# A scan kernel whose sum over the state is made by transposes that accumulate in PSUM, with y and z turned to tokens on the partitions

### Which function is being tuned?

```python
xz = h @ in_proj_w                       # 128 -> 512
x, z = jnp.split(xz, 2, axis=-1)         # 256 inner channels each
...
def step(hstate, ins):
    x_t, dt_t, B_t, C_t = ins
    dA = jnp.exp(dt_t[..., None] * A)
    hstate = hstate * dA + (dt_t * x_t)[..., None] * B_t[:, None, :]
    y_t = jnp.einsum('bdn,bn->bd', hstate, C_t)      # the sum over the state
    return (hstate, y_t)
...
y = jnp.swapaxes(ys, 0, 1) + x * D_skip
y = y * jax.nn.silu(z)
mamba_out = y @ out_proj_w
hidden = residual + mamba_out
```

### Which lines change?

`y` is held with tokens on the partitions. `sum_state` no longer multiplies by the identity with 512 columns: it sends each 128 x 128 block of `hc` through a TensorE transpose that accumulates in PSUM, eight blocks a state step. The product with D, which starts each sum, is made block by block in the new layout, and so is z in the input projection. After the gate, `c_yt` turns y back by eight transposes into two PSUM banks, ScalarE copies them to `yt`, and the output projection reads those. At step 2 the order on TensorE becomes: turn y back, start the next sum, sum one state entry, output projection. ScalarE's copies stand first in its step 2. The rotation of the `CW` banks has two uses more.

```diff
-        C_FREED = [("c_sq", 1, 1), ("c_ln", 1, 1)]
+        C_FREED = [("yt_ready", H, 1), ("yt_ready", H, 2), ("c_sq", 1, 1), ("c_ln", 1, 1)]
...
+        def y_block(t, h):
+            return Y[t // 2][:, (t % 2) * DI + h * P:(t % 2) * DI + (h + 1) * P]
...
-            def a_in(j, first):
+            def a_in_x(j):
                 pe.wait_ge(s["a_hn"], j + 1)
-                for h in range(2):
-                    c = h if first == A_X else 2 + h
-                    mm(a_take(first + h, j)[:, :], w_in[:, c * P:(c + 1) * P], hn, start=True, stop=True)\
+                for h in range(H):
+                    mm(a_take(A_X + h, j)[:, :], w_in[:, h * P:(h + 1) * P], hn, start=True, stop=True)\
                         .then_inc(s[f"a{h}_full"], 1)
+            def a_in_z(j):
+                for k in range(2):
+                    w = a_take(A_Z + k, j)
+                    for t in (2 * k, 2 * k + 1):
+                        last = mm(w[:, (t % 2) * DI:(t % 2 + 1) * DI], hn[:, t * P:(t + 1) * P], w_in[:, DI:2 * DI],
+                                  start=True, stop=True)
+                    last.then_inc(s[f"a{k}_full"], 1)
...
+            def c_yt(j):
+                pe.wait_ge(s["yg_ready"], j + 1)
+                for h in range(H):
+                    w = c_take(C_YT + h, j)
+                    for t in range(TG):
+                        last = pe.transpose(w[:, t * P:(t + 1) * P],
+                                            yg[:, t // 2, (t % 2) * DI + h * P:(t % 2) * DI + (h + 1) * P], ident[:, :])
+                    last.then_inc(s[f"c{h}_full"], 1)
             def c_out(j, q):
-                pe.wait_ge(s["yg_ready"], j + 1)
+                pe.wait_ge(s["yt_ready"], H * (j + 1))
...
             def start_y(g, q):
-                for h in range(H):
-                    mm(Y[h][:, :], d_diag[:, h, :], xs_[:, q, h, :], start=True, stop=False)
+                for t in range(TG):
+                    for h in range(H):
+                        mm(y_block(t, h), xs_[:, q, h, t * P:(t + 1) * P], d_diag[:, h, :],
+                           start=(t % 2 == 0 and h == 0), stop=False, skip_group_check=True)
             def sum_state(g, n):
                 pe.wait_ge(s["hc_done"], g * NS + n + 1)
-                for h in range(H):
-                    last = mm(Y[h][:, :], ident[:, :], hc[:, n % RING_P, h, :], start=False, stop=(n == NS - 1))
+                for t in range(TG):
+                    for h in range(H):
+                        last = mm(y_block(t, h), hc[:, n % RING_P, h, t * P:(t + 1) * P], ident[:, :], is_transpose=True,
+                                  start=False, stop=(n == NS - 1), skip_group_check=True)
                 last.then_inc(s["nsum_done"], 1)
...
                 elif n == 2:
-                    c(c_out, qa)
+                    c(c_yt)
                     if has_scan:
                         start_y(g, q)
-                    total(2), a(a_xnt)
+                    total(2), c(c_out, qa), a(a_xnt)
...
-                    a(a_in, A_X), c(c_dense, 0, 0), c(c_dense, 1, 0), a(a_in, A_Z), total(2)
+                    a(a_in_x), c(c_dense, 0, 0), c(c_dense, 1, 0), a(a_in_z), total(2)
...
+            def c_yt(j):          # ScalarE
+                for h in range(H):
+                    filled(act, "c", C_FREED, C_YT + h, j)
+                    f(yt[:, h, :], CW[h][:, :], ACT.Copy).then_inc(s["yt_ready"], 1)
...
-                    a(normalised, xn, mv_a, rstd_a, "a", "a_xn"), da(4), c(c_hid)
+                    c(c_yt), a(normalised, xn, mv_a, rstd_a, "a", "a_xn"), da(4), c(c_hid)
...
-                for h in range(H):
-                    last = dve.tensor_tensor(yt[:, h, :], Y[h][:, :], zs[:, q, h, :], ALU.mult)
+                for k in range(2):
+                    last = dve.tensor_tensor(yg[:, k, :], Y[k][:, :], zs[:, q, k, :], ALU.mult)
```

More of the change, by code:

```diff
@@ L82, in build @@
             "bc_rows_out", *(f"bc_in{r}" for r in range(RING_C)), "da_ready", "bx_done", "h_done", "hc_done", "nsum_done",
-            "c_dve", "c_act", "yg_ready", "hid_ready", "c_sq", "c_ln", "c_rms", "c_hn", "c_silu", "c_prod",
+            "c_dve", "c_act", "yg_ready", "yt_ready", "hid_ready", "c_sq", "c_ln", "c_rms", "c_hn", "c_silu", "c_prod",
             "c_scaled", "x2_ready", "c_mv", "c_rstd", "c_shift", "c_n2", "c_h2t", "c_h2tok", "c_eq", "c_onehot",
@@ L165, in build @@
         prod_c = sb("prod_c", [P, FC, GT])
-        yt = prod_c[:, 0:H, :]
+        yt, yg = prod_c[:, 0:H, :], prod_c[:, H:FC, :]
         wmod = prod_c[:, :, :].rearrange("p c t -> p (c t)")[:, 0:6 * D]
@@ L244, in build @@
         A_XNT, A_SSQ, A_X, A_Z, A_PROJ, A_DTT, A_DT = 0, 1, 2, 4, 6, 7, 8
-        C_OUT, C_SSQ, C_FFN, C_DOWN, C_OGT, C_N2T, C_BACK, C_LOGIT, C_RANK, C_SHARED_FFN, C_SHARED = (
-            0, 1, 2, 10, 11, 12, 13, 14, 15, 16, 24)
+        C_YT, C_OUT, C_SSQ, C_FFN, C_DOWN, C_OGT, C_N2T, C_BACK, C_LOGIT, C_RANK, C_SHARED_FFN, C_SHARED = (
+            0, 2, 3, 4, 12, 13, 14, 15, 16, 17, 18, 26)
+        def y_block(t, h):
+            return Y[t // 2][:, (t % 2) * DI + h * P:(t % 2) * DI + (h + 1) * P]
         def chained(eng, name, per_group):
```

### Where does the old version spend its time?

One profiled execution on the slowest core, in us unless ns is written; L12 is line 12 of the kernel. 1 busy time (PEld: TensorE's weight loads), 2 busy tenths in 40 slices (PEclk: granted clock), 3 DMA queues, 4 the chain that ended last, 5 costly groups with the idle time before them and its releaser, 6 DMA issues.

```text
span 1044.7 us, 10482 instructions
## 1 busy us (share of the span) xinstructions
PE 785.6 (75%) x2407; PEld 380.9 (36%) x2408; DVE 736.8 (71%) x992; ACT 472.4 (45%) x844; POOL 397.4 (38%) x275
## 2 busy tenths in 40 slices
PE   4547588878876887788678768877877657988992
PEld 3223233333433333333333333333333324555551
DVE  4269997878888788888588898878784242444445
ACT  1557636546563656466356636563442312222220
POOL 2015552454335444534344354445434041323231
PEclk9859979898998999998979899989889777999996
DMA  7044442323333323323232323334355001101105
GB/s 199 0 104 115 130 122 80 104 67 105 90 94 90 101 79 94 112 71 103 71 101 79 99 89 106 78 89 111 95 171 164 1 26 38 35 30 35 35 25 169
DMA packets 68145, 91.59 MB, mean 88 GB/s; under 512 B 7104, under 2 KB 30992, under 8 KB 68112
## 3 DMA queue, kind: packets, MB, share of 16 engines
q1 hardware_dynamic: 65552, 85.98, 29.7%
q0 software_dynamic: 2560, 5.27, 1.4%
HBM read 82.81 MB, written 8.41 MB: 87 GB/s over the span
## 4 chain that ended last, share of the span: by engine, by line
PE 49%; DVE 21%; ACT 13%; issue 13%; DMA 1%; SPq 1%; POOL 1%; DVEq 1%; ACTq 0%; POOLq 0%
PE bank L596 10%; PE bank L668 9%; PE bank L745 7%; DVE hs L1255 6%; DVE bx L1246 5%; ACT da L955 5%; PE bank L759 4%; PE bank L654 3%; PE bank L611 3%; PE bank L586 2%; DVE prod_c L1173 2%; PE bx L752 2%; PE bank L564 1%; DVE a_or_experts L1125 1%; ACT act_c L917 1%
## 5 line engine op out<-in xcount | busy, mean ns | idle before, releaser
L453 POOL TENSOR_TENSOR hc<-hs,bcs 128x1024 f32<-128x1024 f32 x128 | 300.9, 2351 | 448.6 <-DVE bx L1246 448.4
L668 PE MATMUL bank<-hc,ident 128*128 128x512 f32 x512 | 268.8, 656 | 48.4 <-POOL hc L453 48.2
L1255 DVE TENSOR_TENSOR_SCAN hs<-da,bx 128x1024 f32<-128x1024 f32 x128 | 292.6, 2286 | 6.0
L955 ACT ACTIVATE da<-dt,neg_a 128x510 f32<-128x510 f32 x256 | 165.0, 708 | 14.1 <-DVE hs L1255 10.4
L668 PEld LDWEIGHTS bank<-hc,ident 128*128 128x128 f32 x512 | 102.8, 209 | 185.8 <-issue 112.7
L1246 DVE TENSOR_TENSOR bx<-keep,bcs 128x1024 f32<-128x1024 f32 x128 | 157.3, 1229 | 10.1 <-issue 6.5
L1173 DVE TENSOR_TENSOR prod_c<-act_c,bank 128x512 f32<-128x512 f32 x64 | 43.5, 679 | 60.7 <-PE bank L596 54.0
L917 ACT ACTIVATE act_c<-bank 128x512 f32<-128x512 f32 x64 | 38.2, 598 | 97.3 <-PE bank L596 97.2
L498 POOL DMA_INDIRECT ys_rows<-hs,row_idx x40 | 39.1, 977 | 112.1 <-ACT number L1028 87.0
L1353 DVE COPY da<-bx 128x512 f32<-128x512 f32 x40 | 27.7, 692 | 58.0 <-PE bx L752 57.9
L1027 ACT ACTIVATE hs<-bx 128x128 f32<-128x128 f32 x40 | 11.1, 278 | 111.9 <-PE bx L741 111.9
(11 more groups left out here) (213 smaller groups left out, 1039.4 us busy)
## 6 DMA issues: line engine op xcount, KB each, us to landing
bcs<-bc_rows SPq DMA_DIRECT2D x128, 512.0 KB, 4.7
a_or_experts<-in_L_ffn_W SPq DMA_DIRECT2D x16, 256.0 KB, 5.9
hs<-xs_rows SPq DMA_DIRECT2D x40, 64.5 KB, 1.8
x_all<-in_L_attn_hidden_states SPq DMA_DIRECT2D x8, 256.0 KB, 5.2
bcs<-in_L_ffn_W SPq DMA_DIRECT2D x8, 256.0 KB, 4.3
keep<-ys_rows SPq DMA_DIRECT2D x8, 256.0 KB, 4.7
out<-x_all SPq DMA_DIRECT2D x8, 256.0 KB, 3.5
ys_rows<-hs,row_idx POOLq DMA_INDIRECT x40, 2.2
```

The costliest lines, as they stand in the source:

```text
L453: pool.tensor_tensor(hc[:, n % RING_P], hs[:, n % RING_H], bcs[:, n % RING_C, 1].unsqueeze(1).broadcast_to([P, H, GT]), ALU.mult)\
L668: last = mm(Y[h][:, :], ident[:, :], hc[:, n % RING_P, h, :], start=False, stop=(n == NS - 1))
L955: last = f(da[:, n % RING_A, h, :, 1:S], dt[:, q, h, :].rearrange("p (b t) -> p b t", b=GB)[:, :, 1:S], ACT.Exp, scale=neg_a[:, h, n:n + 1])
L1255: dve.tensor_tensor_scan(hs[:, n % RING_H].rearrange("p h t -> p (h t)"), da[:, n % RING_A].rearrange("p h b t -> p (h b t)"), bx[:, :], 0 ...
```

### What were the times without the change?

| | |
|---|---|
| time, median of 3 runs | 1045.85 us (1042.82 to 1048.48) |
| the profiled execution: time / span | 1046.69 us / 1044.7 us |
| mean granted TensorE clock | 0.895 of full speed |
| busy: TensorE matmul, VectorE, ScalarE, GpSimd | 785.6, 736.8, 472.4, 397.4 us |

### What was expected?

In the scan stage no engine is full; TensorE, VectorE and ScalarE take turns on a chain through each group. The sum was 1046 - 45 + 30 = 1031 us, predicted as 1030 us, range 1000 to 1065 us.

### What happened to the run time?

The kernel now needs 0.9% more time.

The changed kernel takes 1056.48 us (median of 20 runs, 1045.01 to 1067.02) against 1043.12 us of the kernel before (20 runs, 1039.13 to 1048.75). The ratio is 1.009, with a 95% interval of 1.0062 to 1.0119: slower by about 0.9%. The ratio leaves out runs over 1.5% above the fastest of their kernel; the profiled execution of the change is such a long one (1063.17 us, span 1060.9 us). On the whole its longer runs have the lower granted clock: 1045.01 us at a mean of 0.839, 1056.43 us at 0.825, 1067.02 us at 0.817. In the profile before, the clock was 0.895.

A forecast was written before the change was run, and what follows sets the result against it.

The forecast's parts named there:

- added pieces: New work at step 2, where the last group's back part starts: 3 to 4 us for each of eight groups, about 30 us.
- The transposes' price: In the sum over the state: eight transposes take 0.9 us on the chain, about half of one sum's 1.72 us.
- the first term: Sum over the state, scan stage: halving its 94 us on the chain gives 47 us, of which 45 were counted.
- ScalarE's two copies: At step 2: about 0.6 us each, ahead of work in a stretch where ScalarE is busy 9.90 us of 10.
- the turning back and the product with D: At step 2 on TensorE: turning y back 0.9 us, up to twice that; product with D 2.7 us against 1.73.
- The rival: TensorE's clock: transposes do not hold it up, it falls towards 0.57, matmuls lengthen, about 1085 us; chance 0.2.

### Why was the prediction wrong?

The prediction was 1030 us, 1000 to 1065 us, with 0.60 for faster: 45 us saved on the chain by halving the sum, 30 us lost to added pieces. The kernel became slower, by a ratio of 1.009 (1.0062 to 1.0119). Its 1056.5 us lie inside the wide range, but on the other side of the kernel before, to which 0.23 had been given.

**The main cause is TensorE's clock.** The short sum leaves TensorE idle for longer between its pieces; its mean granted clock fell from 0.895 to between 0.82 and 0.84, in the scan stage from 0.91 to 0.81, and other matmuls got slower. Experiments show it. With the long sum put back in the changed kernel the clock was back at 0.883 to 0.887. Halving the sum alone, in the kernel before, with ordinary matmuls and nothing added, made it slower: 1051.3 against 1044.9 us, at a clock of 0.82, with the unchanged matmuls busy 567.0 us where they were busy 516.8. And matmuls with zeros, put into TensorE's waits and of no use but to keep it busy, took the loss away: 30 in the scan of nearly every group brought the change from 1056.5 to 1025.8 us with the scan stage at a clock of 0.99, and 18 brought the kernel before, whose clock is nearer to full, from 1046.1 to 1027.9 us at 0.98. With the clock held up in this way the two are level (0.9828 and 0.9835 of the time of the kernel before); without it the change is slower by 9 us by the ratio and 13 by the medians (1056.48 - 1043.12).

**The transposes' price was right.** Four take 0.45 us, so eight should take 0.9: they took 0.87 us at full clock, and the sum's share of the chain fell from 9% to 4% of the span.

**The step that failed is the first term, that halving the sum's time on the chain takes 45 us off the whole.** It took the length of a matmul on the chain as a saving, and kept all other lengths as they were. With the transposes in place of the sum and nothing else changed, the kernel took 1050.5 us against 1044.9: no saving at all. In the changed kernel the place of the sum on the chain went to TensorE's other pieces, from 40% of the span to 44%, some longer at the lower clock and some added; with the sum alone halved it went in good part to VectorE, whose scan and its input took 14% of the chain where they had 11%. With the clock at 0.98 a halved sum was worth 5 to 8 us, within the noise, and that with extra matmuls that took 6% of the chain themselves. How the missing 45 us divide between the clock and what stood close behind the sum on the chain stays open.

**The added pieces were over-priced.** 30 us were counted, nearly all on the chain; with the long sum put back and all else of the change in place the kernel took 1058.5 us against 1044.9, so 14 us, and with the clock held up 6 us (1019.5 to 1025.8). ScalarE's two copies, 1.2 us a group in the forecast, were off the chain: they ran after ScalarE had been idle for 4.23 us, about when TensorE made the product with D, and not in the stretch behind it where ScalarE is busy 9.90 of 10 us. And the turning back and the product with D ran at the low clock in place of the projection, which then took 1.72 us where it had taken 3.78: with the long sum put back, TensorE's run of pieces at step 2 took 9.1 us on the average of six groups, against 8.2 before. These 0.9 us stand where 3 to 4 had been counted, and make about 7 of the 14 us; where the rest arises is not shown.

**The rival was named, and its mechanism was wrong.** A falling clock was the strongest way to a slower kernel, with 0.2, because transposes might not hold the clock up. The clock did fall, but not for that reason: with the transposes replaced by ordinary matmuls of the same length the clock was 0.82 again, and the time 1065.8 us. The Trainium skill, page "TensorE: Matmul & The Clock Gate", Part 4, says that transposes do not count as busy in the same way; these runs, with float32 transposes, show no difference between the two, and the measurement decides. The same page of the Trainium skill, Part 1, says that throttled is the default state and that activity releases it; the traces agree, with 0.50 in the stretch where TensorE was busy 2.50 of 10 us. The rival's 1085 us, for which no sum was given, was too much as well: the clock in the scan stage is 0.81, not near the 0.57 of the idle stretch.

### What carries over to other kernels?

Where the granted clock is below 1 and TensorE shares the chain with other engines, shortening a matmul does not only save its length: the engine idles more, and here the clock fell and the matmuls around it got longer (50 us with halved sums). So a length on the chain is no saving as it stands, and the matmuls that stay have to be priced at the clock that the change leaves, for which the rows of the idle stretch are a warning. Test such a gain before building it, by cutting the work in half without caring for the result: that run (1051.3 us here, against 1044.9) would have ended this change. And where the clock is low, a few matmuls that add zeros, put into waits, are worth a trial by themselves: they made the kernel before 1.65% faster (0.9797 to 0.9873).

### What did the runs show that was not expected?

When the change was priced, it had not been expected that less TensorE work alone makes a kernel slower (1.0075, 1.0047 to 1.0104, with halved sums), and useless work makes it faster (0.9835, with 18 extra matmuls a group in the kernel before). Nor that pieces added behind a wait can take up the time at a slow clock: the turning back of y ran at half clock, and the projection behind it took 1.72 us where it had taken 3.78. Nor that one kernel's runs spread with its clock: the change ranges from 1045.0 us at 0.839 to 1067.0 us at 0.817, more than twice as wide as the kernel before (1039.1 to 1048.8), on the same program and data.
